# Self-attention with keys in the partitions, one shift for eight sequences, in one program with the cross-attention

**Trace summary.** The page is one execution under the profiler, slowest core; times in us unless marked ns, Lnnn a source line. Parts: engine busy times, 40 slices in busy tenths (PEclk is TensorE's granted clock), DMA queues, the critical chain, the costliest instruction groups (busy, mean ns, idle before and its releaser), DMA issues.

```text
span 471.3 us, 17661 instructions
## 1 busy us (share of the span) xinstructions
PE 431.8 (92%) x7905; PEld 325.6 (69%) x7905; DVE 221.0 (47%) x505; ACT 264.8 (56%) x328; POOL 72.2 (15%) x79
## 2 busy tenths in 40 slices
PE   4578876899999999999999999999999999999993
PEld 1255554377677667766776677667477898999993
DVE  2689947245544553554455445543258432111114
ACT  1033443666776677668767777777457533444450
POOL 0967600000000000000000000020104003111102
PEclk9779997599999999999999999999999999999998
DMA  8400001001220121012201220201200003011001
GB/s 244 142 0 3 1 1 65 3 9 62 69 69 30 42 69 69 21 51 68 68 4 68 69 68 4 68 3 49 93 1 2 0 1 135 3 60 67 6 1 45
DMA packets 6956, 21.63 MB, mean 46 GB/s; under 512 B 1001, under 2 KB 3314, under 8 KB 6882
## 3 DMA queue, kind: packets, MB, share of 16 engines
q1 hardware_dynamic: 6882, 20.51, 13.2%
HBM read 20.05 MB, written 0.46 MB: 44 GB/s over the span
## 4 chain that ended last, share of the span: by engine, by line
PE 70%; issue 7%; DVE 3%; ACT 3%; POOL 1%; DMA 1%; POOLq 0%; ACTq 0%; DVEq 0%
PE ps L826 18%; PE ps L842 15%; PE ps L694 9%; PE ps L685 8%; PE ps L1503 8%; PE ps L1483 6%; PE ps L555 3%; ACT probs L983 2%; DVE xt L577 1%; DMA contexts_or_experts<-in_experts 1%; PE ps L856 1%; POOL y_cross L624 1%; PE ps L664 0%; PE ps L868 0%; DVE acc L1668 0%
## 5 line engine op out<-in xcount | busy, mean ns | idle before, releaser
L983 ACT ACTIVATE probs<-ps,shift 125x896 f32<-125x896 f32 x192 | 179.4, 1006 | 80.2 <-PE ps L826 80.2
L826 PE MATMUL ps<-q_own,k_t 32*125 32x224 f32 x1536 | 95.2, 377 | 2.5 <-ACT probs L983 2.4
L826 PEld LDWEIGHTS ps<-q_own,k_t 32*125 32x125 f32 x1536 | 66.6, 185 | 39.4 <-ACT probs L983 30.0
L842 PEld LDWEIGHTS ps<-probs,values 125*32 125x32 f32 x3072 | 75.5, 110 | 21.1 <-issue 15.4
L842 PE MATMUL ps<-probs,values 125*32 125x168 f32 (+1 forms) x3072 | 86.2, 260 | 0.2 <-ACT probs L983 0.2
L1570 ACT ACTIVATE hid<-ps,b 128x512 f32<-128x512 f32 (+1 forms) x72 | 42.8, 636 | 47.9 <-PE ps L1483 47.8
L1503 PE MATMUL ps<-contexts_or_experts,hid 128*128 128x128 f32 x504 | 59.3, 276 | 2.2 <-DVE acc L1668 1.8
L1503 PEld LDWEIGHTS ps<-contexts_or_experts,hid 128*128 128x128 f32 x504 | 58.4, 192 | 3.1 <-issue 2.0
L704 DVE COPY values<-ps 125x512 f32<-125x512 f32 x45 | 31.1, 692 | 44.7 <-PE ps L694 43.8
L694 PE MATMUL ps<-wts,contexts_or_experts 128*32 128x128 f32 (+1 forms) x1536 | 50.7, 273 | 0.0
L1668 DVE SCALAR_TENSOR_TENSOR acc<-ps,comb,acc 128x128 f32<-128x128 f32 x60 | 17.1, 345 | 71.5 <-PE ps L1503 71.5
(11 more groups left out here) (133 smaller groups left out, 301.3 us busy)
## 6 DMA issues: line engine op xcount, KB each, us to landing
contexts_or_experts<-in_ctx_t SPq DMA_DIRECT2D x16, 750.0 KB, 4.2
contexts_or_experts<-in_experts SPq DMA_DIRECT2D x9, 512.0 KB, 3.2
const<-in_constants SPq DMA_DIRECT2D x1, 738.0 KB, 5.5
mask_rows<-in_mask SPq DMA_DIRECT2D x1, 656.2 KB, 10.7
xt<-in_x_t SPq DMA_DIRECT2D x2, 224.0 KB, 3.1
xn<-in_x SPq DMA_DIRECT2D x1, 448.0 KB, 8.7
wts<-in_w_t SPq DMA_DIRECT2D x1, 384.0 KB, 4.9
out<-y_cross SPq DMA_DIRECT2D x1, 256.0 KB, 2.3
```

The lines of the kernel that those rows point to most:

```text
L826: last = nc.tensor.matmul(ps[0:KW, bank, at:at + GW], k_t[u][rows_, t * KW:(t + 1) * KW], q_own[u][rows_, :, :].rearrange("p h s -> p (h s ...
L842: last = nc.tensor.matmul(ps[32 * g:32 * g + 32, OUT_BANK, at:at + w], values[u][0:KW, t, VC * h:VC * h + 32], probs[j % 2][0:KW, bank, fi ...
L983: nc.scalar.activation(probs[j % 2][0:KW, 2 * pair:2 * pair + 2, :], ps[0:KW, 2 * pair:2 * pair + 2, 0:2 * GW], ACT.Exp, bias=shift[u][0:K ...
```

**Old kernel.**

| quantity | value |
|---|---|
| median of 3 runs | 472.76 us (471.78 to 474.07) |
| profiled execution, its own time | 472.57 us |
| span of the profile | 471.3 us |
| mean granted TensorE clock | 0.964 |
| busy over the span: PE / PEld | 431.8 us (92%) / 325.6 us (69%) |
| busy over the span: ACT / DVE / POOL | 264.8 (56%) / 221.0 (47%) / 72.2 us (15%) |

**Computes.**

```python
def _L0_attn_ref(x, Wq, bq, Wk, bk, Wv, bv, Wo, bo, slopes):
    ...   # q, k, v: projections of x, cut into 16 heads of 8
    scores = jnp.einsum('bhqd,bhkd->bhqk', q, k) / jnp.sqrt(jnp.float32(d))
    pos = jnp.arange(s)
    dist = (pos[None, :] - pos[:, None]).astype(x.dtype)
    scores = scores + slopes[None, :, None, None] * dist[None, None]
    attn = jax.nn.softmax(scores, axis=-1)
    ctx = jnp.einsum('bhqk,bhkd->bhqd', attn, v)
    ...
    return ctx @ Wo.T + bo

x = _layernorm(x + _L0_attn_ref(x, ...), axis=-1)
x = _layernorm(x + _L0_xattn_ref(x, ctx_1024, ctx_1024, mask, ...), axis=-1)
x = _layernorm(x + _L0_ffn_ref(x, ...), axis=-1)
```

**Change tried.** The self-attention is rewritten, and the old one stays as a part of the general path. The keys now lie in the partitions (two heads' halves of 64), and four sequences make a unit, so that there are four units. The scores of a unit fill four PSUM banks and one activation takes the exponential of all of them. In place of the row maximum there is one shift for eight sequences, a bound from the largest squared norms of q and k of each head. The position bias becomes a factor exp(slope * position) for each key and head, multiplied into the values and into the weights of the sums of the softmax. Products come out with features in the partitions, so nothing is transposed; the division is done on 128 x 224 sums. The stage has no block of its own: each engine goes on into its part of the cross-attention. The loads are split and reordered, the order of the steps between the stages differs, and the check has a third condition, on the slopes.

```diff
+def sync(sp):       # self-attention
+    sp.dma_start(wts[:, WQ1:WV1, :], w_t[:, WQ1:WV1, :]).then_inc(x_in, 16)
+    sp.dma_start(xt[:, 0:HALF], x_t[:, 0:HALF]).then_inc(x_in, 16)
+    sp.dma_start(bias[:, :], bias_cols).then_inc(x_in, 16)
+    sp.dma_start(const[:, 0:EARLY_CONST], constants[:, 0:EARLY_CONST]).then_inc(early_in, 16)
+    sp.dma_start(xt[:, HALF:TOK], x_t[:, HALF:TOK]).then_inc(rest_in, 16)
+    sp.dma_start(row[:, :], rows).then_inc(rows_in, 16)
+    sp.dma_start(wts[:, WV1:8, :], w_t[:, WV1:8, :]).then_inc(weights_in, 16)
+    ...             # xn, context 0, mask, the other constants, context 1
+def tensor(pe):
+    def value_projection(u): ...
+        for i in range(US):
+            for half in range(2):
+                last = nc.tensor.matmul(
+                    ps[64 * half:64 * half + 64, V_BANK[u], 64 * i:64 * i + 64], xt_wide[:, at:at + 64],
+                    wts[:, WV1, :].rearrange("p (g c r) -> p g c r", g=GROUPS, c=2)[:, :, half, :], ...)
+    def scores(u):
+        ...
+        if u > 0:
+            pe.wait_ge(exp_done, u)
+        for i in range(US):
+            for half in range(2):
+                for g in range(GROUPS):
+                    last = nc.tensor.matmul(
+                        ps[64 * half:64 * half + 64, g, 2 * S * i:2 * S * (i + 1)],
+                        k[rows_, US * u + i, :],
+                        q_sp[u % 2][rows_, i, 2 * half:2 * half + 2, :].rearrange("p h q -> p (h q)"), ...)
+    def products(u):
+        ...
+        for h in range(2):
+            for g in range(GROUPS):
+                nc.tensor.matmul(ps[32 * g:32 * g + 32, bank, 0:n].rearrange("p (s q) -> p s q", s=US),
+                                 w_sp[:, g, h, :], probs[u % 2][:, g, :, h, :], ...)
+        for i in range(US):
+            for h in range(2):
+                for g in range(GROUPS):
+                    last = nc.tensor.matmul(
+                        ps[32 * g:32 * g + 32, bank, n + S * i:n + S * (i + 1)],
+                        v_sp[u % 2][:, i, g, h, :], probs[u % 2][:, g, i, h, :], ...)
+    ...             # projections of q and k, in halves
+    norms(0); value_projection(0); spread_terms(0); scores(0)
+    norms(1); spread_terms(1); value_projection(1); scores(1)
+    value_projection(2); products(0); scores(2)
+    value_projection(3); products(1); scores(3)
+    products(2); products(3)
+def scalar(act):
+    ...             # k, squares of q and k, the position factor
+    for u in range(UNITS):
+        act.wait_ge(scores_done, u + 1)
+        act.wait_ge(shift_ready, 2 * (u // 2) + 2)
+        if u > 1:
+            act.wait_ge(pv_done, u - 1)
+        nc.scalar.activation(probs[u % 2].rearrange("p g s h q -> p g (s h q)"),
+                             ps[:, 0:GROUPS, 0:2 * US * S], ACT.Exp,
+                             bias=shift[:, u // 2:u // 2 + 1]).then_inc(exp_done, 1)
+def take_att(dve, u):
+    ...
+    nc.vector.reciprocal(inv[:, :], ps[:, PV_BANK[u], 0:n]).then_inc(inv_ready, 1)
+    nc.vector.tensor_tensor(att[:, cols], ps[:, PV_BANK[u], n:2 * n], inv[:, :], ALU.mult)
+    nc.vector.tensor_scalar(att[:, cols], att[:, cols], bias[:, BV1:BV1 + 1], None, ALU.add)
 ...
 # cross-attention, tensor:
-for part in range(2):
-    first.multiply(part, part)
-for n in range(NKC):
-    early_v(n)
-pe.wait_ge(k0_ready, 1)
-first.turn(pe, 0, 2)
-project_q(0)
+pe.wait_ge(first_sums.att_ready, 3)
+first.multiply(0, PRODUCT_BANK[0])
+for n in range(NKC):
+    early_k(n)
+early_v(0)
+pe.wait_ge(consts_in, 16)
+first.turn(pe, 0, TURN_BANK)
+pe.wait_ge(k0_ready, 2)
+project_q(0)
+pe.wait_ge(first_sums.att_ready, UNITS)
+first.multiply(1, PRODUCT_BANK[1])
+early_v(1)
+early_v(2)
 ...
 # cross-attention, vector:
-first.take_product(dve, 0, 0)
+first.take_product(dve, 0, PRODUCT_BANK[0])
+first_sums.take_att(dve, UNITS - 1)
 first.norm.apply(dve, 0)
-first.take_product(dve, 1, 1)
+first.take_product(dve, 1, PRODUCT_BANK[1])
 for n in range(NKC):
     dve.wait_ge(k0_ready, n + 1)
     largest_k(0, n)
 ...
-nc.vector.tensor_reduce(flag_f[:, :], ps[:, 4, 0:2], AX.X, ALU.min).then_inc(flag_ready, 1)
+nc.vector.tensor_reduce(flag_f[:, :], ps[:, 4, 0:3], AX.X, ALU.min).then_inc(flag_ready, 1)
 ...
-self_attention()
+attention, first_sums = self_attention(own, large)
+cross, shared = cross_attention(own, ffn, first_sums)
+for part in (attention, cross, experts_mixed):
+    part.sync(nc.sync)
+    ...
```

More of the change, by code:

```diff
@@ L60 @@
 OUT_BANK, PROJ_BANK = 6, 7
+MIDDLE = (S - 1) / 2
+SLOPE_LIMIT = 24.0 / MIDDLE
+NEAR = 30.0
+US = 4
+UNITS = B // US
 HEADROOM = 50.0
@@ L98, in shape_constants @@
         diag[r, r // DH] = 1
-    parts = [("eye", eye), ("head", head), ("in_group", in_group.astype(np.float32)), ("dist", dist),
-             ("own", own.reshape(P, -1)), ("sel", sel.reshape(P, -1)), ("down", down),
-             ("diag", diag.reshape(P, -1))]
+    key = part % 64
+    half = (key[:, None] < S) & (part[:, None] // 64 == np.arange(2)[None])
+    parts = [("head", head), ("eye16", eye[:, 0:H]), ("in_group", in_group.astype(np.float32)), ("half", half.astype(np.float32)),
+             ("position", np.where(key < S, key - MIDDLE, 0.0)[:, None]),
+             ("eye", eye), ("sel", sel.reshape(P, -1)), ("down", down),
+             ("dist", dist), ("own", own.reshape(P, -1)), ("diag", diag.reshape(P, -1))]
     at, where = 0, {}
@@ L109 @@
 CONSTANTS, CONST_AT = shape_constants()
+EARLY_CONST, GENERAL_CONST = CONST_AT["eye"][0], CONST_AT["dist"][0]
 NCONST = CONSTANTS.shape[1]
@@ L123, in build, with path @@
     with ExitStack() as top:
+        signals = [top.enter_context(ExitStack())]
+        handed = []
+        def path():
+            return "" if len(signals) == 1 else "_general"
         def sem(name):
-            return top.enter_context(nc.semaphore(name))
+            handed.append(signals[-1].enter_context(nc.semaphore(name + path())))
+            return handed[-1]
         def tensors(stack):
-            return lambda name, shape, dt=F32: stack.enter_context(nc.sbuf_tensor(name, shape, dt))
+            return lambda name, shape, dt=F32: stack.enter_context(nc.sbuf_tensor(name + path(), shape, dt))
         sb = tensors(top)
@@ L136, in build @@
         xn = sb("xn", [P, NT, P])
-        xt = sb("xt", [P, TOK])
+        xt_wide = sb("xt", [P, TOK + 64 - S])
+        xt = xt_wide[:, 0:TOK]
         att = sb("att", [P, TOK])
@@ L170, in build @@
         q_t = sm("q_t", [P, B, S])
+        q_own = [sm(f"q_own_{u}", [P, HPG, S]) for u in range(2)]
         mask_in = sem("mask_in")
@@ L188, in add_output_bias, with general_self_attention @@
                                            row[:, at:at + P].unsqueeze(1).to_broadcast([P, NT, P]), ALU.add)
[L192 to L208, removed]
+        def general_self_attention():
             with ExitStack() as st:
@@ L222, in self_attention @@
                 o = [sa(f"o1_{u}", [P, P]) for u in range(2)]
-                mask_sb = sa("mask_rows", [PQ, SK])
-                rest_in = sem("x_rest_in")
-                mask_done = sem("mask_max_ready")
+                x_in = sem("x_in_g")
+                rest_in = sem("x_rest_in_g")
+                consts_in = sem("consts_in_g")
                 projected = sem("projected1")
@@ L271, in _ @@
                     def _(sp):
[L272 to L282, removed]
+                        sp.dma_start(xt[:, :], x_t).then_inc(x_in, 16)
+                        sp.dma_start(const[:, GENERAL_CONST:NCONST], constants[:, GENERAL_CONST:NCONST])\
+                          .then_inc(consts_in, 16)
+                        sp.dma_start(xn[:, :, :], x.rearrange("(t p) d -> p t d", p=P)).then_inc(rest_in, 16)
                     @block.gpsimd
@@ L287, in _ @@
                             nc.gpsimd.memset(q_now[u][:, :, S:64], 0.0).then_inc(pads_zero, 1)
-                        nc.gpsimd.memset(eps[:, :], EPS).then_inc(pads_zero, 1)
-                        nc.gpsimd.memset(ones[:, :], 1.0)
-                        pool.wait_ge(consts_in, 48)
+                        pool.wait_ge(consts_in, 16)
                         pool.wait_ge(qk_ready, 2)
@@ L310, in _ @@
                         sweep(step)(pool)
+                        pool.wait_ge(rest_in, 16)
                         add_output_bias(ROW_BO1)
[L315 to L319, removed]
                     @block.tensor
                     def _(pe):
-                        pe.wait_ge(x_in, 48)
+                        pe.wait_ge(x_in, 16)
                         for a in range(2):
-                            if a == 1:
-                                pe.wait_ge(rest_in, 32)
                             for n, w in enumerate((WQ1, WK1)):
@@ L639, in __init__ @@
                     sem(f"{n}_{tag}") for n in ("product", "y_ready", "turned", "xt_ready"))
-            def semaphores(self):
-                return [self.product, self.y_ready, self.turned, self.xt_ready, *self.norm.semaphores()]
```

(158 more changed lines are left out.)

297 lines of the change are left out of this document (272 added, 25 removed).

**Outcome.** Run time went down by 6.4%.

| | before | after |
|---|---|---|
| median of the runs timed together | 472.37 us (471.78 to 474.07) | 441.99 us (441.18 to 445.19) |
| span of the profile | 471.3 us | 440.0 us |
| mean granted clock | 0.964 | 0.988 |
| PE / DVE / POOL busy | 431.8 / 221.0 / 72.2 us | 408.5 / 195.7 / 50.0 us |

The ratio after to before is 0.9364, 95% interval 0.9309 to 0.9419: 30.4 us faster. The predicted time was 449 us, the range 441 to 458: the measured time lies inside it by 1 us. The four runs of the kernel after spread from 441.18 us at a mean granted clock of 0.989 to 445.19 us at 0.972.

What follows compares the result with a forecast made beforehand. The prediction priced the gain by the first cross-attention scores: about 15 us of start, 25 us of TensorE-paced stage and 16.5 us of lead-in put them at 56.5 us instead of 80.45 us, 24 us less: 449 us, range 441 to 458.

Steps and rivals of the forecast that it cites:

- The three parts of the sum: Up to the first cross-attention scores: about 15 us to the first self-attention scores, 25 us of stage, 16.5 us of lead-in.
- The gain is how much earlier the first cross-attention scores start: Start of the cross-attention: first scores at 56.5 us instead of 80.45 us, 24 us less; nothing of substance changes after.
- GpSimd's wait of 11.8 us for the residual: Start of the old kernel: GpSimd waits 11.8 us because the residual stood behind all constants in one load queue; goes away.
- VectorE's subtraction alone costs 13.7 us: Old self-attention: every step passes through VectorE, whose subtraction costs 13.7 us and goes away.
- The start of the new stage up to its first scores: Projections, squares, norms and the bound before the first self-attention scores: about 15 us, since only small loads stand ahead.
- 25 us of TensorE work with some waits: New self-attention: four units of scores and products, four value projections, second norms, some waits for exponentials; ends near 40 us.
- The 2.5 us for the products: New self-attention, per unit: 80 short product instructions, about 2.5 us by the 1.17 us of 48.
- The 1.1 us for a value projection: New self-attention on TensorE: four value projections of about 1.1 us.
- These TensorE terms: New self-attention: scores about 1.8 us and products about 2.5 us per unit, value projections about 1.1 us each.
- The exponential of 1,792 columns: New self-attention: one exponential takes 2 us, twice the 1.0 us of 896 columns.
- The longer lead-in: Before the first cross-attention scores: 16.5 us where 12 us stood; last division, later key maxima, three key projections moved in.
- The way to a slower kernel: New stage: TensorE held at its lower clock, some 35 us of work doubles, about 484 us; chance of slower 0.03.

**Why the prediction was right, and where its sizes were off.**

The kernel went from 472.37 to 441.99 us, and all of the gain arises in the self-attention: the output projection behind it starts at 34.08 us instead of 68.40 us. The main cause is that VectorE no longer makes three full passes over the scores (position bias, row maximum, subtraction) between scores and exponential: with three such passes put back into the new kernel it took 467.2 us, so that 25.2 of the 30.4 us were gone again. That is what the passes cost in the new structure, where nothing runs beside them and the granted clock fell from 1.00 to 0.68, and not their share of the gain. In the old kernel, where they ran beside TensorE's work, leaving maximum and subtraction out gave 11.6 us (461.15 us), some 2 us of it from a higher granted clock by an estimate; TensorE then held each of the eight steps at 4.15 us instead of 5.3 us. Leaving three quarters of the transposes out as well gave about another 3 us (458.03 us), with GpSimd's spreading of the keys as the limit, at 3.6 us a step.

The remaining 16 us or so were not split by a run. The busy times say where they must lie, which is an argument and not a test: GpSimd's spreading and copying took 30.7 us in the old stage (26.7 and 4.0 us) and takes 6.7 us in the new one, and TensorE was busy 47.55 us up to the output projection and is now busy 24.20 us. As long as GpSimd spreads the keys in the old way, a step can't come below its 3.6 us for two sequences; from its first scores to the output projection the new stage takes 20.7 us for sixteen, 2.6 us for two.

The time lies in the predicted range by 1 us. The three parts of the sum (start, stage, lead-in) all came out shorter than predicted, by 1.6, 4.3 and 1.4 us, and within the middle one two errors partly cancelled, as said below.

- "The gain is how much earlier the first cross-attention scores start": right. They moved from 80.45 to 49.14 us, 31.3 us, as much as the span of the profile fell; behind them one stretch was 0.9 us shorter and the rest 0.9 us longer.
- GpSimd's wait of 11.8 us for the residual was named first among what goes away. It was mostly covered: with the old order of loads and waits the new kernel took 445.63 us, so the loads are worth about 3.6 us.
- "VectorE's subtraction alone costs 13.7 us": the row was read rightly, the cause only half. Eight subtractions at the shortest time seen, 1.09 us, are 8.7 us; the other 5.0 us are a slowdown while GpSimd works on the keys.
- The start of the new stage up to its first scores, put at 15 us, was 13.4 us. The part from there to the output projection, put at 25 us of TensorE work with some waits, was 20.7 us, and the stage ended at 34.1 us and not near 40 us. This is the step with the wrong sizes. Of a unit (four sequences) the scores took 1.06 us (1.8 predicted), the products about 1.75 us (2.5), the value projection 0.6 to 0.8 us (1.1). The scores had been scaled by width from a row of another tile shape: by instruction and column the new 32 x 64 tiles cost 1.06 us / (64 x 112) = 0.148 ns, the 32 x 125 tiles that the estimate came from 1.34 us / (24 x 224) = 0.249 ns. The Trainium skill (TensorEngine Tiling, section Tiling Modes) lists eight independent tiles of 32 x 64 where there are four of 32 x 128; the two figures agree with that in direction, at a ratio of 1.7. The 2.5 us for the products does not follow from its row, 1.17 us for 48 instructions: by number 80 of them make 1.95 us, by width less. The 1.1 us for a value projection had no row at all.
- These TensorE terms together were 7 to 8 us too large, and yet the stage was only 4.3 us shorter than predicted. What had been left out is VectorE: from 26.5 us to the output projection at 34.08 us the chain of waits runs on VectorE alone (values times factors, two divisions of 1.5 us, a maximum over the mask of 1.71 us), and TensorE was busy 15.5 of the 20.7 us. Part of the near hit is thus luck.
- The exponential of 1,792 columns took 1.75 us where 2 us were predicted.
- The longer lead-in was right in kind and nearly in size: 15.06 us against 16.5 us predicted and 12.05 us before. The division of the last unit stands in it (1.5 us, as estimated), and the key maxima come only after the second output product. About 1 us of the difference to the prediction is the clock: the first query projection took 1.10 us at 1.00, where the kernel before needed 2.09 us in a lead-in at 0.80.
- The way to a slower kernel, TensorE at its lower clock through the stage, went the other way: the granted clock was 1.00 from 0 to 49 us in the profile, and 0.90 and 0.80 in the same two stages of the kernel before. It is not out of reach, though: with the three passes put back, TensorE had 22.5 us of work in 45.2 us and a mean granted clock of 0.68, which lies between the levels of 1.2 and 2.4 GHz.
- The merging of the two programs, to which the prediction gave nothing, stays open: with a barrier between them the kernel took 443.92 us, which its interval doesn't separate from 441.99 us, and which leaves room for anything from nothing to about 5 us.

**What to carry to other kernels.**

In a stage where one engine is at its limit, look at the second and third limit before pricing the change: here VectorE, TensorE and GpSimd stood at 5.2, 4.15 and 3.6 us per step, so that relieving VectorE alone was worth 11.6 us where relieving all three, with an earlier start, was worth 30.4 us. Look also at what will hold the new form: here it is VectorE again, at the end of the stage. What a piece of work costs when it is put back into the new form (25.2 us) is not what leaving it out of the old form gives. A shift that bounds the scores for many rows, and a bias that can go into the values and sums as a factor, take whole passes out of the chain between scores and exponential. Scale a TensorE term only from rows of the same tile shape: here two shapes differed by 1.7 in the price of a column.

**What the runs showed of the hardware.**

**A VectorE instruction with two SBUF inputs is held up by GpSimd.** The tile view of the old subtraction (duration as min/median/max), then a multiplication of 128 x 16 in the new kernel while GpSimd ran its 1.68 us spreading from 14.65 us on, then the same instruction in the new kernel with three VectorE passes over the scores put back, when GpSimd was idle:

```profile
L507 DVE TENSOR_TENSOR sc<-sc,row_max x8: 1091/1734/2415, 23.1 to 60.4; 128x896 f32<-128x896 f32 x8
```

```profile
L779 DVE TENSOR_TENSOR factor_in_half<-factor,const x1: 1464/1464/1464, 14.9 to 14.9; 128x16 f32<-128x16 f32 x1
```

```profile
L780 DVE TENSOR_TENSOR factor_in_half<-factor,const x1: 165/165/165, 20.5 to 20.5; 128x16 f32<-128x16 f32 x1
```

1,464 against 165 ns for the same 16 columns: the small one ended at 16.36 us, when GpSimd's instruction ended (16.33 us). The bias pass, whose one input is in PSUM, and the maximum, which has one input, took 1.09 us throughout, GpSimd busy or not. The Trainium skill (SBUF — State Buffer, section Terms) says that the loser of the port pair that the two engines share fully blocks, and the GPSIMD Engine Reference (section Specifications) that instructions with two SBUF inputs are among those affected; both agree with these rows.

**Less work for TensorE made the kernel slower.** With three quarters of the transposes out the old kernel took 475.89 us against 471.7 us, with a granted clock of 0.73 and 0.79 from 40 to 60 us, where the kernel before had 1.00. The mean clock of the nine runs was 0.946 to 0.963, that of the twelve of the kernel before 0.964 to 0.977. That the lower clock comes from the lighter load is the likeliest reading, but no run isolates it.

**An exponential over four PSUM banks costs less than two over two.** 1,792 columns in 128 partitions took 1.75 us, 896 columns in 125 partitions 1.0 us.

**The reciprocal is dear by the column**: 1.55 us for 224 columns, where a multiplication of the same width took 0.39 us.
